# Expert layer of a gated cross-attention block: tiles in pairs, sixteen row buffers, two engines normalising

## The chip, the cores and the metric

The kernel runs on one core of a Trainium2 chip. The metric is the time of one execution on the device in microseconds (us), and the smaller the better. A core has TensorE (PE) for matmuls, with its weight loads shown apart (PEld), VectorE (DVE), ScalarE (ACT), GpSimd (POOL) and SyncE (SP). Each has its own stream of instructions, and they meet only at semaphores. Sixteen DMA engines move the data.

## The reference

Tokens are 64 x 128 = 8192 rows of 256 numbers. A cross-attention with 16 heads comes first, then an expert layer in which each token passes through one of 32 small networks, the one that its router picks:

```python
x = x + jnp.tanh(g_xattn[0]) * xattn(_layernorm(x), ctx_768, ...)
# expert layer, h = _layernorm(x), D = 256, H = 64, E = 32
routed_idx = jnp.argmax(h @ router_w.T + router_b, axis=-1)
y_e = relu(relu(h @ weights1[e] + bias1[e]) @ weights2[e] + bias2[e])
x = x + jnp.tanh(g_ffn[0]) * y_{routed_idx}
```

## The kernel before

**First part.** Sixteen groups of four batches go through attention in a software pipeline written out by hand (`schedule`, `step`). It also computes the router's choice and a place for each token, and POOL scatters each token's row to `expert_rows` in DRAM, sorted by expert. A row has 260 words: the token after attention, its scale and shift of the layer norm, its number. Nothing of this part is touched by the change but a few instructions at its start.

**Tables and fillers.** Then VectorE works out where each expert's rows begin and end. An expert's rows are cut into tiles of 128; so there are 64 + 32 = 96 tiles, the last of each expert partly filled. So that no tile holds rubbish, SP writes 128 filler rows behind each expert's end, 32 transfers in four groups of eight (`pad_rows`), from one small tile of zeros. The packed table `trow` holds the expert of each tile, four tiles to a word, and the first row of each tile.

**The tile loop.** Every engine runs over the 96 tiles in the same order, each with its own part (`fstep`), unrolled on PE, ACT and DVE:

- SP (L433 to L436) waits until the buffer is free (`f_out`), and loads a tile's 128 rows into one of the eight buffers `gt`. It sends the first eight tiles, then the fillers of the other three groups, and then waits for the second group of fillers (`pads_landed`) and goes on with tile 8.
- DVE `normed` (L1002): scale and shift of the 128 x 256 tile into `gn` (printed as `yin`).
- PE `moved` (L1290): two transposes into a bank `S`.
- ACT `moved_hi` (L744) rounds it to half precision, DVE `moved_lo` (L1008) takes the rest: so each number is kept as a sum of two halves.
- PE `hidden` (L1297, printed as the helper's L1177): six matmuls of 128 x 128 with the expert's first weights, which are two halves as well.
- ACT `hidden` (L750, L752): relu with the bias `b1c` of this expert, once as a half and once as a full number for the lower 64 rows; DVE `hidden_lo` (L1014) takes the difference.
- PE `output` (L1307 to L1309): a matmul of two rows that adds the second bias (`ones16` times `b2s`), and two with the second weights, 256 columns each.
- ACT `relu_out` (L759), then DVE `finish` (L1021, L1023): times the gate, plus the token, and a copy of the row's number.
- POOL `two_tiles` (L585 to L592), once for two tiles: a small carrying instruction (L463), then two scattered transfers to `out` (L590).

On PE one step does `moved` of tile t, `hidden` of tile t - 1 and `output` of tile t - 3. The weights of a tile stand at an address that depends on its expert. So PE, and ACT for `b1c`, load the packed word with the experts every fourth tile (`load_row`, L283) and work with registers before the matmuls. SP and POOL run the same loop with a counter in a register (`Fori`).

The banks, `gn`, `gx`, `hs` and `yr` are double; the results `yo` have eight places.

Of the kernel before, what the change touches and what calls it, by code (L numbers as in the profile page):

```python
# [29 lines left out]
ACT = mybir.ActivationFunctionType  # L30
# [29 lines left out]
BODY = 24  # L60
# [38 lines left out]
def build(nc, x, ctx_t, g2, wq, bq, wk, bk, wv, bv, wo, bo, rw, rb, w1, b1, w2, b2, out):  # L99
    es = ExitStack()  # L100
    with es:
# [38 lines left out]
        b1c = sb("b1c", [P, E])  # L140
        b2hl = sb("b2hl", [E, 2, D], F16)
# [46 lines left out]
        b2raw = ot_flat[0:E, 4 * P:4 * P + D]  # L188
        rw_raw = ot_flat[:, 6 * P:6 * P + KT * E].rearrange("p (k e) -> p k e", k=KT)
# [36 lines left out]
        gt = x2[:].rearrange("p a b n -> p (a b) n")  # L226
        yr = xn2[:, 0:2, :]
        ido = posn[:].rearrange("p b e -> p (b e)")[:, 0:NG].bitcast(U32)
        yo = [buf[:, b, :] for buf in (xin, xn) for b in range(GB)]
        gn = yin_flat[:, 0:2 * D].rearrange("p (g n) -> p g n", g=2)  # L230
        hr = yin_flat[:, 2 * D:2 * D + 2 * P].rearrange("p (g n) -> p g n", g=2)
        b2s = qstk[0:2, 0:2, :, :].rearrange("p a b n -> p (a b n)")
        gx = qs[:].rearrange("p a k t -> p (a k t)")[:, 0:4 * KT * P].rearrange("p (g a k t) -> p g a k t", g=2, a=2, k=KT)
        hs = ks[:].rearrange("p a k t -> p (a k t)")[:, 0:2 * P].rearrange("p (g t) -> p g t", g=2)
# [7 lines left out]
        gb_a gb_done row_in pool_set av_set b2_hi b2_lo b2_rows  # L242
# [7 lines left out]
        f_norm f_t f_hi f_lo f_h f_hs f_hr f_hlo f_y f_yr f_out f_carry""".split()  # L250
# [12 lines left out]
        t_in = [sem(f"t_in{n}") for n in range(NG)]  # L263
# [22 lines left out]
        def tiles_schedule(eng, fstep, lead, experts=(), scale=1):  # L286

            words, held = {}, {}  # L290

            def tiles(t):

                def get(d):
                    j = t + d
                    if not 0 <= j < TILES:
                        return None
                    if d in experts and j not in held:
                        held[j] = eng.snap(((words[j // PACK] >> (5 * (j % PACK))) & (E - 1)) * scale)
                    return (j, j % NG, j // NG, held.get(j))  # L300
                return get

            for t in range(-lead, TILES + 4):
                if experts and 0 <= t < TILES and t % PACK == 0:
                    words[t // PACK] = load_row(eng, 0, t // PACK, 1, E ** PACK - 1)[0]
                fstep(tiles(t))
# [3 lines left out]
        def _(sp):  # L310
# [21 lines left out]
            sp.dma_start(b1c[:, :], b1).then_inc(s_["bias_in"], 16)  # L332
            sp.dma_start(b2raw[:, :], b2).then_inc(s_["bias_in"], 16)
# [76 lines left out]
            for n in range(2):  # L410
                sp.dma_start(b2s[n:n + 1, :], b2hl[:, n, :]).then_inc(s_["b2_rows"], 16)
# [21 lines left out]
            def tile(n, lap, r):  # L433

                wait(sp, s_["f_out"], lap * NG + (n + 1 - NG))
                sp.dma_start(gt[:, n, :], rows[bass.ds(r, P), :]).then_inc(t_in[n], 16)  # L436

            def tiles_of(lap):

                for m in range(0, NG, NG // 2):  # L440
                    first = load_row(sp, 1, lap * NG + m, NG // 2, PADS)
                    for n in range(NG // 2):
                        tile(m + n, lap, first[n])
# [14 lines left out]
        def _(pool):  # L458
# [136 lines left out]
            with pool.Fori(0, TILES // NG) as it:  # L595
                for n in range(0, NG, 2):
                    two_tiles(n, it)
# [3 lines left out]
        def _(act):  # L601
# [159 lines left out]
            def fstep(at_):  # L761

                for d, stage in ((0, moved_hi), (-2, hidden), (-4, relu_out)):
                    t = at_(d)
                    if t is not None:
                        stage(t)
# [601 lines left out]
```

## Time and profile before

| | |
|---|---|
| median of 3 runs | 786.17 us (784.62 to 787.52) |
| the profiled execution | 789.68 us |
| its span in the profile | 787.8 us |
| share of the span: PE, DVE, ACT, POOL | 79%, 73%, 59%, 59% |
| mean granted clock of TensorE | 0.913 of full speed |

A line of the profile names the engine, the line of the kernel, the operation, its output and its inputs, its start in us from the span's start and its duration. What stands behind it in brackets is the idle time of the engine before it, and who ended it. Names are those of the memory, so one name can stand for several uses: `yin` is `gn`, `qs` is `gx`, `ks` is `hs`, `xn` is `yr` or half of `yo`. Register instructions are not counted as busy.

### The profile page before, as it was taken

What the parts mean: (1) busy time and instruction counts of PE and PEld (TensorE: products, weight loads), DVE (VectorE), ACT (ScalarE), POOL (GpSimd) and SP (SyncE); (2) the same over time, 40 slices, a digit from 0 to 9 for tenths busy, and PEclk for the clock granted to TensorE, in tenths of its full rate; (3) what the DMA queues carried; (4) which work ended last, traced back from release to release, by engine and by line L of the source; (5) the groups of instructions that cost most, each with busy time, mean ns of one, the idle gap of its engine ahead of it and who ended that gap; (6) DMA issues with size and microseconds to landing.
All of it is one profiled execution on the core that took longest, in us unless ns stands there. A gap on an engine that the chain in (4) does not pass through costs nothing.

```text
span 787.8 us, 22770 instructions
## 1 busy us (share of the span) xinstructions
PE 624.4 (79%) x7430; PEld 382.5 (49%) x7430; DVE 574.9 (73%) x1575; ACT 468.2 (59%) x996; POOL 461.5 (59%) x690
## 2 busy tenths in 40 slices
PE   1546899999999999999999998778324788888981
PEld 0323455665665665655655655555212454444540
DVE  2324778888888898898898887775542688888882
ACT  4232467667667667667667666556012588887882
POOL 3455446567767768768768754255421466666664
PEclk9976899999999999999999997999555599999896
DMA  4299577657758748758658636101045344444430
GB/s 128 86 184 205 128 198 191 150 156 192 166 163 196 169 158 198 160 163 203 154 175 197 157 115 116 56 30 57 27 140 168 116 141 135 142 140 131 128 97 0
DMA packets 77866, 110.55 MB, mean 140 GB/s; under 512 B 11558, under 2 KB 64443, under 8 KB 74688
## 3 DMA queue, kind: packets, MB, share of 16 engines
q1 hardware_dynamic: 70080, 92.23, 46.8%
q0 software_dynamic: 7680, 16.93, 6.3%
q8 instruction: 64, 1.05, 0.6%
q14 instruction: 42, 0.34, 0.1%
HBM read 70.68 MB, written 42.27 MB: 143 GB/s over the span
## 4 chain that ended last, share of the span: by engine, by line
PE 42%; issue 18%; DVE 16%; POOL 12%; ACT 6%; DMA 2%; SPq 1%; POOLq 1%; ACTq 0%; DVEq 0%
PE M L1177 11%; POOL out L590 8%; PE AV L1100 7%; PE S L1078 7%; PE M L1266 6%; DVE mx L815 5%; DVE xt L844 4%; DVE ot L922 3%; PE ST L1177 3%; POOL carry_p L463 2%; PE S L1205 2%; DMA w2r<-w 2%; ACT pt L643 2%; DVE st L886 2%; PE S L1249 1%
## 5 line engine op out<-in xcount | busy, mean ns | idle before, releaser
L815 DVE TENSOR_REDUCE mx<-S 128x4 f32<-128x512 f32 x256 | 170.9, 685 | 26.2 <-PE S L1078 24.4
L643 ACT ACTIVATE pt<-ST 128x512 f32<-128x512 f32 x256 | 150.3, 603 | 32.9 <-PE ST L1084 31.9
L1078 PE MATMUL S<-kstk,qstk 48*128 48x128 f16 x1024 | 102.6, 223 | 17.2 <-DVE mx L815 14.9
L1100 PE MATMUL AV<-pt,v 128*18 128x128 f32 x2048 | 104.6, 282 | 5.6 <-ACT pt L643 5.6
L1084 PE MATMUL ST<-qstk,kstk 49*128 49x128 f16 x1024 | 101.9, 221 | 0.5 <-ACT pt L643 0.5
L1078 PEld LDWEIGHTS S<-kstk,qstk 48*128 48x128 f16 x1024 | 58.6, 96 | 82.1 <-issue 47.6
L463 POOL TENSOR_TENSOR carry_p<-zero_e 128x1 f32<-128x1 f32 x97 | 23.0, 237 | 113.3 <-DVE posi L837 56.1
L1177 PE MATMUL ST<-qs,w1s 128*128 128x128 f16 x576 | 68.3, 241 | 9.0 <-issue 4.1
L569 POOL DMA_INDIRECT expert_rows<-x,posi x64 | 63.4, 991 | 17.2 <-issue 17.1
L744 ACT CAST qs<-S 128x256 f16<-128x256 f32 x96 | 35.7, 372 | 61.4 <-PE S L1290 60.1
L1290 PE MATMUL S<-ident,yin 128*128 128x128 f32 x192 | 42.9, 310 | 33.3 <-DVE yin L1002 25.4
L1177 PEld LDWEIGHTS ST<-qs,w1s 128*128 x576 | 44.0, 104 | 37.4 <-issue 29.5
L844 DVE TENSOR_TENSOR xt<-M,xt 128x512 f16<-128x512 f32 x64 | 43.4, 679 | 23.1 <-ACT xt L676 18.2
L590 POOL DMA_INDIRECT out<-xin,posn x48 | 49.1, 1024 | 18.4 <-issue 18.4
L1084 PEld LDWEIGHTS ST<-qstk,kstk 49*128 49x128 f16 x1024 | 57.7, 95 | 3.4 <-issue 1.7
L590 POOL DMA_INDIRECT out<-xn,posn x48 | 48.8, 1016 | 17.4 <-issue 17.2
L1177 PE MATMUL M<-xt,wq_s 128*128 128x512 f16 x192 | 52.6, 418 | 7.9 <-DVE xt L844 7.9
L1002 DVE TENSOR_SCALAR yin<-x 128x256 f32<-128x256 f32 x96 | 40.3, 420 | 25.1 <-DMA x<-expert_rows 24.8
L1266 PE MATMUL M<-wo_s,xt 128*128 128x256 f16 x384 | 46.0, 278 | 10.9 <-DVE xt L844 10.9
L1100 PEld LDWEIGHTS AV<-pt,v 128*18 128x18 f32 x2048 | 35.9, 96 | 34.2 <-ACT pt L643 10.1
L721 ACT CAST xt<-S 128x512 f16<-128x512 f32 x32 | 17.2, 589 | 53.9 <-PE S L1249 53.9
L681 ACT ACTIVATE qs<-M,bqk 128x512 f16<-128x512 f32 x32 | 22.0, 687 | 45.4 <-PE M L1177 45.4
(182 smaller groups left out, 1504.8 us busy)
## 6 DMA issues: line engine op xcount, KB each, us to landing
x<-expert_rows SPq DMA_DIRECT2D x96, 130.0 KB, 2.1
xin<-x SPq DMA_DIRECT2D x16, 512.0 KB, 7.9
yin<-ctx_t SPq DMA_DIRECT2D x16, 512.0 KB, 7.6
q_image<-qs SPq DMA_DIRECT2D x64, 128.0 KB
k_image<-ks SPq DMA_DIRECT2D x64, 128.0 KB
qstk<-q_image SPq DMA_DIRECT2D x32, 256.0 KB, 5.3
kstk<-k_image SPq DMA_DIRECT2D x32, 256.0 KB, 7.7
xres<-x SPq DMA_DIRECT2D x16, 512.0 KB, 6.4
```

The costliest lines, as they stand in the source:

```text
L569: g_.indirect_dma_start(out=rows[:, :], out_offset=bass.IndirectOffsetOnAxis(ap=posi[:, b:b + 1], axis=0), in_=x2[:, r.par, b, :], in_offs ...
L590: g_.indirect_dma_start(out=out, out_offset=bass.IndirectOffsetOnAxis(ap=ido[:, m:m + 1], axis=0), in_=yo[m], in_offset=None, bounds_check ...
L643: a_.activation(pt[:, c % NPT, :], ST[c % 2][:], ACT.Exp, scale=0.25 / (WS * WS)).then_inc(s_["exp_done"], 1)
L815: v_.reduce_max(mx[:, b, CH * cc:CH * cc + CH], S[(c + 1) % 2][:].rearrange("p (h t) -> p h t", h=CH), X).then_inc(s_["s_max"], 1)
L844: v_.tensor_tensor(dst, src, hi, ALU.subtract).then_inc(s_[done], 1)
L1002: v_.tensor_scalar(gn[:, n % 2, :], gt[:, n, 0:D], gt[:, n, D:D + 1], gt[:, n, D + 1:D + 2], ALU.mult, ALU.add).then_inc(s_["f_norm"], 1)
L1078: last = t_.matmul(S[(c + 1) % 2][:, cols], qstk[row:row + STACK, n1.tri, hp, tok], kstk[row:row + STACK, n1.tri, hp, tok], start=True, st ...
L1084: last = t_.matmul(ST[c % 2][:, cols], kstk[row:row + STACK + 1, g.tri, hp, tok], qstk[row:row + STACK + 1, g.tri, hp, tok], start=True, s ...
L1100: last = t_.matmul(AV[b % 2][32 * i:32 * i + VW, cc * P:(cc + 1) * P], v[:, g.tri, h:h + VW], pt[:, c % NPT, i * P:(i + 1) * P], start=Tru ...
L1177: last = t_.matmul(bank, w, m, start=(n == 0), stop=(n == len(pairs) - 1))
L1266: last = t_.matmul(M[b // 2][:, (b % 2) * D:(b % 2) * D + D], at[:, i, t, tok], wo_s[:, j, t, :], start=(t == 0 and n == 0 and b % 2 == 0) ...
L1290: last = t_.transpose(S[n % 2][:, k * P:(k + 1) * P], gn[:, n % 2, k * P:(k + 1) * P], ident[:])
```

## The change

The 96 tiles become 48 pairs, and each stage treats a pair in one step.

- A pair's transposes fill a whole bank `S` (512 columns). `moved_hi` and `moved_lo` work on 128 x 512 instead of 128 x 256, `relu_out` and `finish` too, `hidden_hi` and `hidden_lo` on 256 columns instead of 128.
- Of a pair, DVE normalises the first tile and ACT the second.
- The first bias is no longer ACT's: PE adds it with a matmul of two rows (`b1s` times `ones16`, L1311 of the changed kernel), one for each tile. With it the full-number copy `hr` and ACT's instruction for it are gone; `hidden_lo` reads the bank. ACT needs no expert numbers any more.
- PE loads two packed words every fourth pair.
- The rows have sixteen buffers instead of eight: the other eight lie in `v`, which is free by then.
- SP's and POOL's loops over tiles are written out. SP still sends all fillers, in the same order.
- One step of PE is `moved` of pair p, `hidden` of pair p - 1, `output` of pair p - 2.

```diff
+NT = 16
+PAIRS = TILES // 2
-        gt = x2[:].rearrange("p a b n -> p (a b) n")
+        gt = (x2[:].rearrange("p a b n -> p (a b) n"),
+              v[:].rearrange("p a n -> p (a n)")[:, 0:NG * ROW].rearrange("p (b n) -> p b n", b=NG))
...
+            def tiles_of(k):
+                for m in range(k * NG, k * NG + NG, NG // 2):
+                    first = load_row(sp, 1, m, NG // 2, PADS)
+                    for t in range(m, m + NG // 2):
+                        wait(sp, s_["f_out"], t // 2 + 1 - NT // 2)
+                        sp.dma_start(gt[t % NT // NG][:, t % NG, :], rows[bass.ds(first[t - m], P), :]
+                                     ).then_inc(t_in[t % NT], 16)
...
             tiles_of(0)
             for k in range(1, E // PADS_AT):
                 pad_rows(k)
-            for lap in range(1, E // NG):
-                pads_landed(lap)
-                tiles_of(lap)
-            with sp.Fori(E // NG, TILES // NG) as it:
-                tiles_of(it)
+            for k in range(1, TILES // NG):
+                if k < E // PADS_AT:
+                    pads_landed(k)
+                tiles_of(k)
...
+            def normed(p):
+                j, i, m, lap = p
+                act.wait_ge(t_in[(2 * j + 1) % NT], (2 * j + 1) // NT * 16 + 16)
+                wait(act, s_["f_t"], j + (-1))
+                a_.activation(gn[:, i, 1, :], gt[lap % 2][:, 2 * m + 1, 0:D], ACT.Identity,
+                              bias=gt[lap % 2][:, 2 * m + 1, D + 1:D + 2], scale=gt[lap % 2][:, 2 * m + 1, D:D + 1]
+                              ).then_inc(s_["f_norm1"], 1)
...
-                a_.activation(hs[:, n % 2, :], ST[n % 2][:, 0:P], ACT.Relu, bias=b1c[:, bass.ds(e, 1)],
-                              scale=1.0 / WS).then_inc(s_["f_hs"], 1)
-                a_.activation(hr[H:P, n % 2, :], ST[n % 2][H:P, 0:P], ACT.Relu, bias=b1c[H:P, bass.ds(e, 1)],
-                              scale=1.0 / WS).then_inc(s_["f_hr"], 1)
+                a_.activation(hs[:, i, :, :], ST[i][:, 0:2 * P].rearrange("p (u t) -> p u t", u=2), ACT.Relu
+                              ).then_inc(s_["f_hs"], 1)
...
             def fstep(at_):
-                for d, stage in ((1, normed), (0, moved_lo), (-2, hidden_lo), (-4, finish)):
+                for d, stage in ((1, normed), (0, moved_lo), (-1, hidden_lo), (-2, finish)):
...
+            def hidden(p):
+                j, i, m, lap = p
+                pe.wait_ge(s_["f_lo"], j + 1)
+                wait(pe, s_["f_hlo"], j + (-1))
+                for u in range(2):
+                    e = held[2 * j + u]
+                    bank = ST[i][:, u * P:(u + 1) * P]
+                    t_.matmul(bank, b1s[:, bass.ds(e, P)], ones16[:], start=True, stop=False)
+                    for n in range(KT * 3):
+                        k, (w, x_) = n // 3, THREE[n % 3]
+                        last = t_.matmul(bank, w1s[:, w, bass.ds(e + k * P, P)], gx[:, i, x_, u, k, :],
+                                         start=False, stop=(n == KT * 3 - 1))
+                last.then_inc(s_["f_h"], 1)
```

PE's stream in the tile loop, before: from the transposes of a tile to the last matmul of `hidden` of the tile before it. An `ISA` and a `REGISTER_ALU` here are register instructions.

```order
L1290 MATMUL S<-ident,yin 128x128 [waits f_lo,f_norm]
L1290 MATMUL S<-ident,yin 128x128
L1177 REGISTER_ALU [waits f_hr,f_lo]
L1177 REGISTER_ALU
L1177 ISA
L1177 MATMUL ST<-qs,w1s 128x128
L1177 ISA
L1177 MATMUL ST<-qs,w1s 128x128 x2
L1177 ISA
L1177 MATMUL ST<-qs,w1s 128x128
L1177 ISA
L1177 MATMUL ST<-qs,w1s 128x128 x2
```

The same place in the changed kernel, the second tile of a pair's `hidden` and the start of `output`:

```order
L1311 REGISTER_ALU x2
L1311 ISA
L1311 MATMUL ST<-ones,kstk 128x128
L1314 REGISTER_ALU
L1314 MATMUL ST<-qs,w1s 128x128
L1314 ISA
L1314 MATMUL ST<-qs,w1s 128x128 x2
L1314 ISA
L1314 MATMUL ST<-qs,w1s 128x128
L1314 ISA
L1314 MATMUL ST<-qs,w1s 128x128 x2
L1325 REGISTER_ALU [waits f_yr,f_hlo]
```

The second tile of a pair has no wait of its own and no transposes ahead of it; a two-row matmul (`ones,kstk`) with its register instructions has come in before the six.

SP's stream between the last filler and tile 8, before:

```order
L419 DMA expert_rows<-pad 128x260
L283 TENSOR_LOAD w1r [waits pads_done1]
L283 ISA x8
L436 ISA [waits f_out]
L436 DMA x<-expert_rows 128x260
```

and in the changed kernel:

```order
L413 DMA expert_rows<-pad 128x260
L285 TENSOR_LOAD w1r [waits pads_done1]
L285 ISA x8
L433 ISA
L433 DMA v<-expert_rows 128x260
```

The tile goes to the new buffers and waits for no result; it stands behind the same fillers.

## Rows read from the trace of the kernel before

**Rows 1.** Busy time in two stretches: PE, PEld, DVE, ACT, POOL, then clock, DMA.
```profile
614.00:630.00 16.00, 15.24 (x88) 9.60 (x88) 12.93 (x43) 11.80 (x32) 8.88 (x12) 0.58 0.39 116
630.00:706.00 76.00, 66.10 (x486) 37.65 (x486) 67.64 (x221) 63.95 (x176) 50.79 (x67) 1.00 0.47 139
```

**Rows 2.** Timeline of SP's transfers: start, us until the last is issued, count.
```profile
589.77 20.16 SPq L419 DMA_DIRECT2D expert_rows<-pad  x24
611.56 1.41 SPq L436 DMA_DIRECT2D x<-expert_rows  x3
```

**Rows 3.** Timeline of PE, the first transposes behind that (tile 8).
```profile
614.16 0.69 PE L1290 MATMUL S<-ident,yin 128*128 128x128 f32 x2 [15.21 <-DVE yin L1002]
```

**Rows 4.** Timeline of PE, a tile at half clock.
```profile
618.19 0.64 PE L1290 MATMUL S<-ident,yin 128*128 128x128 f32 x2
618.62 0.85 PE L1177 MATMUL ST<-qs,w1s 128*128 128x128 f16 x6
619.40 0.39 PE L1307 MATMUL AV<-qstk,ones 2*128 x1
619.72 0.39 PE L1308 MATMUL AV<-w2s,ks 128*128 x1
...
620.12 0.63 PE L1290 MATMUL S<-ident,yin 128*128 128x128 f32 x2
```

**Rows 5.** Timeline of PE, a round of four tiles at full clock, and one tile.
```profile
650.63 0.41 PE L1290 MATMUL S<-ident,yin 128*128 128x128 f32 x2 [0.46 <-DVE qs L1008]
...
656.68 0.27 PE L1309 MATMUL AV<-w2s,ks 128*128 x1
657.40 0.41 PE L1290 MATMUL S<-ident,yin 128*128 128x128 f32 x2 [0.44 <-DVE qs L1008]
657.82 0.69 PE L1177 MATMUL ST<-qs,w1s 128*128 128x128 f16 x6
658.44 0.27 PE L1307 MATMUL AV<-qstk,ones 2*128 x1
658.64 0.28 PE L1308 MATMUL AV<-w2s,ks 128*128 x1
658.76 0.27 PE L1309 MATMUL AV<-w2s,ks 128*128 x1
658.87 0.38 PE L1290 MATMUL S<-ident,yin 128*128 128x128 f32 x2
```

**Rows 6.** Load of the experts' word on PE: ns least, median, most.
```profile
L283 PEldq TENSOR_LOAD <-w1r x21: 297/302/527, 621.4 to 762.2; - x21
```

**Rows 7.** Timeline of PE, the shortest tile, near the end (tiles 93 and 94).
```profile
764.61 0.38 PE L1290 MATMUL S<-ident,yin 128*128 128x128 f32 x2
...
765.99 0.39 PE L1290 MATMUL S<-ident,yin 128*128 128x128 f32 x2
```

**Rows 8.** Groups of instructions: busy us, mean ns of one, idle before, releasers.
```profile
L1002 DVE TENSOR_SCALAR yin<-x 128x256 f32<-128x256 f32 x44 | 18.7, 424 | 0.4 <-DMA x<-expert_rows 0.3
...
L844 DVE TENSOR_TENSOR xt<-M,xt 128x512 f16<-128x512 f32 x62 | 42.0, 679 | 19.2 <-ACT xt L676 18.2 <-ACT xt L693 1.0
...
L846 DVE SCALAR_TENSOR_TENSOR qs<-M,bqk,qs 128x512 f16<-128x512 f32 x32 | 23.8, 744 | 9.1 <-ACT qs L681 9.1
...
L744 ACT CAST qs<-S 128x256 f16<-128x256 f32 x44 | 16.3, 371 | 8.1 <-PE S L1290 7.3
...
L643 ACT ACTIVATE pt<-ST 128x512 f32<-128x512 f32 x256 | 150.3, 603 | 32.9 <-PE ST L1084 31.9
```

**Rows 9.** Timeline of POOL in the tile loop.
```profile
655.58 1.04 POOL L590 DMA_INDIRECT out<-xin,posn  x1 [0.43 <-issue]
656.93 0.98 POOL L590 DMA_INDIRECT out<-xin,posn  x1 [0.30 <-issue]
658.05 0.28 POOL L463 TENSOR_TENSOR carry_p<-zero_e 128x1 f32<-128x1 f32 x1 [0.15 <-DVE posn L1023]
```

**Rows 10.** Timeline of DVE, a tile that comes late.
```profile
714.41 0.62 DVE L1002 TENSOR_SCALAR yin<-x 128x256 f32<-128x256 f32 x1 [1.30 <-DMA x<-expert_rows]
```

More of the change, by code:

```diff
@@ L59 @@
 NG = 8
-BODY = 24
+NT = 16
+PAIRS = TILES // 2
 NOBODY = 1 << 20
@@ L284, in load_row, with tiles_schedule, pairs @@
                                                             min_val=0, max_val=top)[1]
-        def tiles_schedule(eng, fstep, lead, experts=(), scale=1):
-            words, held = {}, {}
-            def tiles(t):
+        def tiles_schedule(fstep, lead):
+            def pairs(p):
                 def get(d):
[L295 to L300, printed above, removed]
-                return get
[L303 to L306, printed above, removed]
+                    j = p + d
+                    return (j, j % 2, j % (NG // 2), j // (NG // 2)) if 0 <= j < PAIRS else None
+                return get
+            for p in range(-lead, PAIRS + 3):
+                fstep(pairs(p))
         @block.sync
@@ L757, in relu_out @@
+            def relu_out(p):
+                j, i, m, lap = p
                 act.wait_ge(s_["f_y"], j + 1)
                 wait(act, s_["f_out"], j + (-1))
-                a_.activation(yr[:, n % 2, :], AV[n % 2][:, 0:D], ACT.Relu, scale=1.0 / WS).then_inc(s_["f_yr"], 1)
+                a_.activation(yr[:, i, :, :], AV[i][:].rearrange("p (u n) -> p u n", u=2), ACT.Relu,
+                              scale=1.0 / (WS * WS)).then_inc(s_["f_yr"], 1)
             def fstep(at_):
[L763 to L766, printed above, removed]
@@ L768, in _ @@
-            tiles_schedule(act, fstep, lead=0, experts=(-2,))
+                for d, stage in ((1, normed), (0, moved_hi), (-1, hidden_hi), (-2, relu_out)):
+                    p = at_(d)
+                    if p is not None:
+                        stage(p)
+            tiles_schedule(fstep, lead=1)
         @block.vector
@@ L1303, in output @@
+            def output(p):
+                j, i, m, lap = p
                 pe.wait_ge(s_["f_hlo"], j + 1)
                 wait(pe, s_["f_yr"], j + (-1))
[L1305 to L1309 removed]
@@ L1311, in fstep @@
-            def fstep(at_):
-                t0, t1, t3 = at_(0), at_(-1), at_(-3)
-                if t0 is not None:
-                    moved(t0)
-                if t1 is not None:
-                    hidden(t1)
-                if t3 is not None:
-                    output(t3)
-            tiles_schedule(pe, fstep, lead=0, experts=(-1, -3), scale=D)
+                for u in range(2):
+                    cols = bass.ds(held[2 * j + u], D)
+                    bank = AV[i][:, u * D:(u + 1) * D]
+                    t_.matmul(bank, ones16[:], b2s[:, cols], start=True, stop=False)
+                    t_.matmul(bank, hs[:, i, u, :], w2s[:, 0, cols], start=False, stop=False)
+                    last = t_.matmul(bank, hs[:, i, u, :], w2s[:, 1, cols], start=False, stop=True)
@@ new lines, in output @@
+                last.then_inc(s_["f_y"], 1)
+            def fstep(at_):
+                p0, p1, p2 = at_(0), at_(-1), at_(-2)
+                if p0 is not None:
+                    if p0[0] % 4 == 0:
+                        for n, word in enumerate(load_row(pe, 0, p0[0] // 2, 2, E ** PACK - 1)):
+                            words[p0[0] // 2 + n] = word
+                    moved(p0)
+                    experts(p0[0])
+                if p1 is not None:
+                    hidden(p1)
+                if p2 is not None:
+                    output(p2)
```

152 lines of the change are left out of this document (71 added, 81 removed).

## The prediction

> **What bounds the kernel now.** I read first the busy time by stretches. In the tile loop at full clock [rows 1] no engine is full, and three are close: of 76.00 us DVE works 67.64, PE 66.10, ACT 63.95. Such a table doesn't tell who leads, so the next view is PE's timeline [rows 5]. There the loop has a beat of four tiles: 650.63 to 657.40, 6.77 us, that is 3.39 us for two tiles. Three tiles in four follow one another without a hole: 657.40 to 658.87, 1.47 us. Before the fourth there is a hole, 656.68 to 657.40, 0.72 us where the same step otherwise takes 0.11 (658.76 to 658.87): PE reads the packed word, 0.30 us for the load alone [rows 6], and works on it. The shortest tile of all takes PE 1.38 us [rows 7]; so of the 1.47 some 0.09 is waiting for ACT and DVE. The loop thus has two bounds that take turns: PE with its words, and ACT and DVE, which then have to catch up.
>
> Ahead of the loop stands another bound. SP issues 24 fillers over 20.16 us from 589.77 and can load tile 8 only at 611.56 [rows 2]; PE has nothing to do for 15.21 us and starts again at 614.16 [rows 3]. The clock is then at its lower level (1.2 GHz): 0.58 on the mean over 614 to 630 means 13.4 us at 0.5 and the rest at 1, so it rises at about 627.4 [rows 1]. There a tile takes 618.19 to 620.12, 1.93 us [rows 4].
>
> **The change, part by part.**
>
> Buffers. The eight new ones don't help over the hole, since tile 8 stands behind the same 24 fillers on SP: its load still goes out at 611.56. Pair 4 needs tile 9 too, and three loads take 1.41 us to issue [rows 2], so the restart slips by some 0.6 us, to 614.8. What the buffers can save is a late tile: once the queue is ahead by eight more tiles, the 1.30 us that DVE waited at 714.41 [rows 10] should not come back, nor the lower clock behind it. The whole of this I take from the difference between the mean and the beat: from 614.16 to 765.99 [rows 3, 7] the kernel before needs 151.8 us for tiles 8 to 94.
>
> DVE. For two tiles now: 0.42 for one normalisation, 0.68 for a subtraction at 512 columns, about 0.48 for `hidden_lo` (the 0.74 of the three-operand form at 512 columns, less 256 columns at 0.96 a ns), 0.74 for `finish` and a short copy [rows 8]. That is below 2.6 us. ACT: 0.37 and a bit for its normalisation, 0.60 at 512 columns twice, 0.38 for `hidden_hi`: 2.0 us [rows 8]. Before, they were busy for 3.0 and 2.9 us in two tiles (their shares of [rows 1] times 3.39). So neither sets the beat any longer, and their waits fall out of PE's 1.47. The waits that are new: PE waits for ACT's normalisation, and behind `relu_out` of the step before ACT has this (0.4), `moved_hi` (0.60), then DVE `moved_lo` (0.68): 2.3 us with `relu_out` itself, against a step of 3.24 and the next transposes, after which `hidden` wants the pair. Hand-overs included, over 1 us is left.
>
> PE for a pair at full clock, from [rows 5]:
> - four transposes and the registers before `hidden`: 0.42 for two, and twice 0.11 more: 0.64;
> - twice six matmuls: 2 x 0.62 = 1.24;
> - two new two-row matmuls: the step from the old one to a 128-row matmul takes 0.20 at 256 columns, at 128 columns 0.05 less: 2 x 0.15 = 0.30;
> - registers before the second tile's `hidden`, which nothing covers: between 0 and the 0.20 that the first has beyond its transposes (0.42 - 0.22): 0.10;
> - `output` twice: 2 x (0.20 + 0.12 + 0.11) = 0.86; between the two a change from 128 rows to two, 0 to 0.09 (0.20 - 0.11): 0.05;
> - less the waits that go, 2 x 0.09 = 0.18.
>
> Together 3.01. The words: one hole of 0.72 - 0.11 = 0.61 in four tiles becomes one in eight, but for two words. The load (0.30 [rows 6]) comes once, the 0.31 behind it twice: 0.92 in four pairs, 0.23 for each. The bounds are 0.61 and 1.22, 0.15 and 0.31 a pair. The beat is **3.24 us a pair** against 3.39. The two parts that people would expect to matter, shorter work of DVE and ACT, are worth only what PE leaves: 0.15 us a pair.
>
> At half clock the array itself fills the time, so a pair costs the 2 x 1.93 of before, the two-row matmuls (0.32 less 0.11 for the missing columns, twice: 0.42 [rows 4]) and 0.1 for registers: 4.4 us.
>
> POOL. Its pair is 0.28 + 0.43 + 1.04 + 0.30 + 0.98 and 0.15 to the next: 3.18 us, and DVE released it even then [rows 9]; 3.03 without that. It fits into 3.24, barely. SP only issues; written-out loops take registers from SP and POOL, which is worth nothing, as neither leads.
>
> The end. After the last pair's transposes there follow two more steps and POOL's two transfers; a pair comes out in bigger pieces than a tile. I add 0.5 us. The start (a bias more to scale, one DMA more ahead of the fillers, both while SP waits anyway) costs nothing that ends late.
>
> **Sum.** Restart at 614.8, 13.2 us at the lower clock make 3.0 pairs (13.2 / 4.4), until 628.0. Pair 47 is 40 pairs on: 628.0 + 40 x 3.24 = 757.6, where before tile 94 stood at 765.99. The gain is 8.4, less 0.5: 7.9 us. Against the profile's own execution, with a span of 787.8 and a time of 789.68, that is 779.9 and 781.8. The median of the runs is 786.17, 3.5 below the profiled execution; I take the difference from the median: **778.3 us**. Each 0.1 us in the beat is 4 us: the time is 648.7 + 40 x beat.
>
> A rule speaks against this sum. Rows first: six matmuls of `hidden` take 0.62, 0.10 us each [rows 5]. The Trainium skill, "TensorE: Matmul & The Clock Gate", section "Back-to-back issue gap", has about 81 ns for a weight load and matmul at 128 columns in a sustained stream. By it the twelve would take 0.97 instead of 1.24, and the beat would be 2.97, below what POOL needs. The trace disagrees with it so far, and in my reading of the order it is the register instructions between the matmuls that make the difference; they are all still there.
>
> **Rivals.**
> - *PE needs less, POOL leads.* If PE's own instructions run ahead behind the four transposes, so that register work is covered (0.10, 0.05 and part of 0.30 fall away), its beat is below 3.1 and POOL's 3.03 to 3.18 sets it. At 3.1 the time is 772.7. For it speaks that at half clock the registers are fully covered: the two transposes to `hidden` take 0.43 there, no more than at full clock [rows 4, 5]. Against it, that at full clock they never are. The Trainium skill's 81 ns would give just this.
> - *PE stays as slow as it was.* PE now has more register instructions in a pair, not fewer, and if the 0.09 was no waiting and the second word costs a whole hole, the beat is 3.01 + 0.18 + 0.31 = 3.50, or 3.39 with one of these: 784.3 at 3.39, 788.7 at 3.50. That is about no change.
> - *Slower: the two-row matmuls.* Each tile now passes four times between 128 rows and two, before only twice. If each passage empties the array and the weight load can't be sent ahead, as the 0.32 against 0.20 at the two clocks hints, and the address registers are then waited for as well, 0.09 more at each of the four new passages of a pair brings 3.24 to 3.60: 792.7. It decides from a beat of 3.44. For it: the step 0.20 against 0.12 is in every tile [rows 5]. Against it: it is small there, and I have counted it once already.
> - *The change doesn't do what it says.* Sixteen buffers may not carry anything, because SP falls behind at the loads or a late transfer is late for another reason. The late tiles would then stay; before, 151.8 us are 13.2 at half clock (3.4 pairs) and 39.6 pairs at 3.39 (134), so all lateness is worth some 4 us at most. That makes 782, still inside the range, and has no case of its own.
>
> **How the numbers follow.** A measurement of this kernel can tell a change of about 0.5% (3.9 us) from none: that is a beat below 3.34 or above 3.54. I give the forecast (3.16 to 3.34) 0.46, POOL leading 0.19, PE as slow as before (3.34 to 3.54) 0.22, the two-row passages 0.13. Faster 0.65, same 0.22, slower 0.13. The range must leave out no more than the slow rival and a little: from POOL's 3.03 (769.9) to 3.50 (788.7), so 770 to 788.5.
>
> **What would show it.** Right: the beat of PE, from one load of words to the next, is near 13.0 us for four pairs; DVE and ACT are busy for 60 to 75% in it; PE's holes are those after the load; the stop before tile 8 is as long as before; no transfer of a tile is waited for later. Wrong: POOL without a gap and DVE waiting for its transfers to land (POOL leads); six matmuls longer than 0.62 or steps above 0.15 after the two-row ones (slow rival); a PE that waits for `normed` on ACT (a chain I took to have slack); or the lower clock in a later stretch, where a pair costs 4.4 us instead of 3.24.

## The result and the profile after

| | before | changed |
|---|---|---|
| median of 26 runs each, in turn on one chip | 787.56 us (784.62 to 794.75) | 798.47 us (775.49 to 826.80) |
| median in a second session (11 and 6 runs) | 786.98 us (785.33 to 794.00) | 799.75 us (790.83 to 817.55) |
| the profiled execution, its span | 789.68, 787.8 us | 791.76, 790.0 us |
| its mean granted clock | 0.913 | 0.882 |

The first session gives the ratio 0.9906 (95%: 0.987 to 0.9942), which is about 780 us and close to my 778.3. This ratio compares only the runs of each kernel that lie near its own fastest, and of the changed kernel those are four of 26. The second session gives 1.0109 (1.0052 to 1.0167). So the forecast is met by the executions in which TensorE's clock stays up, and the usual execution is some 11 us slower than before. That spread belongs to the changed kernel, since the kernel before ran in between and spread by 10 us only. It goes with the clock: 775.49 us at a mean granted clock of 0.918, 798.01 at 0.871, 826.80 at 0.817.

The busy time of the changed kernel by stretches; columns as in [rows 1].

```profile
617.00:644.00 27.00, 25.76 (x138) 15.03 (x138) 14.55 (x32) 12.51 (x26) 11.37 (x17) 0.50 0.45 131
644.00:689.00 45.00, 41.83 (x348) 25.63 (x346) 33.08 (x74) 28.99 (x59) 33.84 (x44) 0.99 0.51 150
689.00:723.00 34.00, 34.00 (x186) 19.92 (x185) 16.76 (x37) 14.56 (x30) 16.98 (x24) 0.51 0.38 115
723.00:771.00 48.00, 45.66 (x388) 28.57 (x387) 36.12 (x80) 30.91 (x63) 36.54 (x48) 1.00 0.39 118
```

Here is the story of the case. DVE and ACT are far from full now (73% and 64% in the second row), as forecast. But the clock (the last figure but two) is at its lower level for 27 us behind the restart instead of 13.2, and again for 34 us in the middle of the loop, where PE works without any hole. No long stop stands ahead of that second stretch, but a small one does: the clock falls at 688.4, right behind PE's hole at the load of the words.

```profile
688.19 0.89 PE L1301 MATMUL S<-ident,yin 128*128 128x128 f32 x4 [0.80 <-issue]
```

The loop's other holes of this kind have 0.70 to 0.82 us of idle time, and the clock stayed up behind each of them. So the hole is where the clock falls, but it is no reason why it falls this time, nor why it stays down.

SP's transfers and PE's restart, against [rows 2] and [rows 3]:

```profile
592.08 20.99 SPq L413 DMA_DIRECT2D expert_rows<-pad  x24
614.70 5.36 SPq L433 DMA_DIRECT2D v<-expert_rows  x8
```

```profile
617.32 1.50 PE L1301 MATMUL S<-ident,yin 128*128 128x128 f32 x4 [15.25 <-DVE yin L999]
```

The stop is as long as before (15.25 against 15.21 us). All of it lies 2.3 us later (592.08 against 589.77). That is the spread from one execution to the next: in another profile of the changed kernel (the first experiment below) the same transfers start at 587.38.

A pair at the lower clock, against the tile of [rows 4]:

```profile
623.13 1.06 PE L1301 MATMUL S<-ident,yin 128*128 128x128 f32 x4
...
626.06 0.39 PE L1325 MATMUL AV<-qstk,ones 2*128 x1
626.38 0.39 PE L1326 MATMUL AV<-w2s,ks 128*128 x1
626.56 0.42 PE L1327 MATMUL AV<-w2s,ks 128*128 x1
626.92 0.39 PE L1325 MATMUL AV<-qstk,ones 2*128 x1
...
627.64 1.06 PE L1301 MATMUL S<-ident,yin 128*128 128x128 f32 x4
```

From 623.13 to 627.64 it takes 4.51 us (forecast: 4.4). Read the starts, since the durations overlap. A second bias, two rows high, to the matmul behind it: 626.06 to 626.38, 0.32. The step back to two rows: 626.56 to 626.92, 0.36. One matmul of 128 rows in a stream of its like takes 0.21 here at 256 columns. So both steps, into a two-row matmul and out of it, take longer than the columns. A pair now has four two-row matmuls. The version further down in which all four are 128 rows high needs 3.71 us, and (4.51 - 3.71) / 4 is 0.20 us for each.

A round at full clock, against [rows 5]:

```profile
651.48 0.63 PE L1301 MATMUL S<-ident,yin 128*128 128x128 f32 x4 [0.76 <-issue]
...
660.06 0.60 PE L1301 MATMUL S<-ident,yin 128*128 128x128 f32 x4
660.60 0.23 PE L1311 MATMUL ST<-ones,kstk 2*128 2x128 f16 x1
660.75 0.51 PE L1314 MATMUL ST<-qs,w1s 128*128 128x128 f16 x6
661.20 0.22 PE L1311 MATMUL ST<-ones,kstk 2*128 2x128 f16 x1
...
661.79 0.28 PE L1325 MATMUL AV<-qstk,ones 2*128 x1
...
662.66 0.27 PE L1327 MATMUL AV<-w2s,ks 128*128 x1
663.63 0.63 PE L1301 MATMUL S<-ident,yin 128*128 128x128 f32 x4 [0.70 <-issue]
```

Four pairs take 651.48 to 663.63, 12.15 us: a beat of 3.04, where I had 3.24. The six matmuls of `hidden` go in 0.45 (660.75 to 661.20) instead of 0.62. The hole at the words is 0.97 (662.66 to 663.63). The load of two words takes this, where one took 0.30 [rows 6]:

```profile
L285 PEldq TENSOR_LOAD <-w1r x10: 536/538/555, 633.8 to 758.5; - x10
```

POOL, against [rows 9], and what DVE waits for behind the restart, against [rows 10] (engine, line, who released it; us in total, times, longest):

```profile
650.20 0.22 POOL L453 TENSOR_TENSOR carry_p<-zero_e 128x1 f32<-128x1 f32 x1
...
652.99 0.22 POOL L453 TENSOR_TENSOR carry_p<-zero_e 128x1 f32<-128x1 f32 x1
```

```profile
DVE xn L1020 <- ACT xn L755: 19.9, 22, 1.5
...
DVE qs L1005 <- ACT qs L742: 3.2, 8, 1.3
```

POOL needs 2.79 us for a pair (650.20 to 652.99), not 3.03 to 3.18. In my reading that is because the registers of its counted loop are gone; no run tests it. ACT is the only one that DVE waits for (these are the first and the last of four such rows). No transfer of a tile is in the list; in the kernel before, DVE waited for four, besides the one of the long stop.

### The profile page after: what moved, and what is told of

Read it like the earlier page. It is cut to its first block, busy times and chain, and to the rows that moved or that the text cites. A ratio compares the mean times of both kernels' runs of the same rounds, so it can differ in the third digit from the quotient of the medians.

```text
span 790.0 us, 21689 instructions
## 1 busy us (share of the span) xinstructions
PE 640.5 (81%) x7526; PEld 393.6 (50%) x7526; DVE 536.9 (68%) x1335; ACT 423.0 (54%) x805; POOL 458.7 (58%) x690
## 4 chain that ended last, share of the span: by engine, by line
PE 59%; DVE 16%; issue 6%; ACT 6%; SPq 5%; DMA 4%; POOL 3%; POOLq 0%; ACTq 0%; DVEq 0%
PE M L1176 11%; PE S L1077 7%; PE AV L1099 7%; PE ST L1314 6%; PE M L1265 6%; DVE mx L812 5%; DVE xt L841 4%; PE S L1301 3%; DVE ot L919 3%; PE AV L1326 3%; PE AV L1325 3%; PE ST L1176 2%; PE ST L1311 2%; PE S L1204 2%; DMA w2r<-w 2%
## 5 line engine op out<-in xcount | busy, mean ns | idle before, releaser
L453 POOL TENSOR_TENSOR carry_p<-zero_e 128x1 f32<-128x1 f32 x97 | 20.0, 206 | 119.7 <-DVE posn L1022 61.8
L1314 PE MATMUL ST<-qs,w1s 128*128 128x128 f16 x576 | 61.6, 253 | 0.1
L1301 PE MATMUL S<-ident,yin 128*128 128x128 f32 x192 | 37.7, 329 | 28.6 <-DVE yin L999 22.9
L580 POOL DMA_INDIRECT out<-xn,posn x48 | 51.1, 1065 | 16.1 <-issue 16.1
L755 ACT ACTIVATE xn<-AV 128x512 f32<-128x512 f32 x48 | 28.7, 597 | 40.6 <-PE AV L1327 40.6
L1265 PEld LDWEIGHTS M<-wo_s,xt 128*128 128x128 f16 x384 | 37.1, 99 | 19.8 <-issue 14.8
L1314 PEld LDWEIGHTS ST<-qs,w1s 128*128 x576 | 40.9, 111 | 9.3 <-issue 0.2
```

The costliest lines, as they stand in the source:

```text
L580: g_.indirect_dma_start(out=out, out_offset=bass.IndirectOffsetOnAxis(ap=ido[:, m:m + 1], axis=0), in_=yo[m // 2][:, m % 2, :], in_offset= ...
L1265: last = t_.matmul(M[b // 2][:, (b % 2) * D:(b % 2) * D + D], at[:, i, t, tok], wo_s[:, j, t, :], start=(t == 0 and n == 0 and b % 2 == 0) ...
L1301: last = t_.transpose(S[i][:, col:col + P], gn[:, i, u, k * P:(k + 1) * P], ident[:])
L1314: last = t_.matmul(bank, w1s[:, w, bass.ds(e + k * P, P)], gx[:, i, x_, u, k, :], start=False, stop=(n == KT * 3 - 1))
```

## The experiments

Two theories stand against each other. A: each two-row matmul between others of 128 rows costs time on the way in and out (a passage), and such matmuls keep or bring TensorE's clock down. B: the stop behind the fillers and the holes at the words do it, whatever the height. Times are medians; the runs were made in three sessions, in each of which the kernel before ran beside them and gave 785.6 to 787.9 us. A mean clock is that of one whole execution.

**The changed kernel again.**

> The changed kernel once more, beside the others on the same chip. Theory A (two-row matmuls): each two-row matmul empties the array before and behind it, the changed kernel has four such passages a tile instead of two, and PE stays or falls at the lower clock because of them. Theory B (stops): the lower clock comes from the stop behind the fillers and from the holes at the packed words, whatever the matmuls' height. Both expect here what the first profile showed: a pair in about 3.04 us at full clock and 4.5 us at the lower one, two stretches at the lower clock in the loop, a mean granted clock of 0.86 to 0.90 and 780 to 805 us.

799.75 us, mean clock 0.841 to 0.887 in all six. Two stretches of the profiled one:

```profile
613.00:655.00 42.00, 40.82 (x237) 23.98 (x237) 22.99 (x51) 20.68 (x43) 19.88 (x27) 0.57 0.43 125
...
690.00:750.00 60.00, 60.00 (x328) 35.34 (x326) 30.00 (x67) 26.15 (x54) 28.91 (x40) 0.52 0.36 106
```

The lower clock stands behind the restart and in the middle of the loop again, for longer still (0.57 on the mean over 42 us, 0.52 over 60). So the first profile was no accident of one execution. The second stretch lasts from 686.5 to 747.9, and it too begins right behind a hole of 0.80 us at the words (PE goes on at 686.44).

**Without the first bias on PE.** The result then lacks this bias.

```diff
-                    t_.matmul(bank, b1s[:, bass.ds(e, P)], ones16[:], start=True, stop=False)
...
-                                         start=False, stop=(n == KT * 3 - 1))
+                                         start=(n == 0), stop=(n == KT * 3 - 1))
```

> The changed kernel without the two-row matmuls of the first bias (this leaves the first bias out of the result); everything else stays. Theory A: the stretch at the lower clock behind the restart is back at about 13 us, there is none later, a pair at the lower clock takes 3.9 us and the mean granted clock is 0.91 or more: 3.4 pairs at 3.9 and 39.6 at 2.95 are 130 us from the restart on instead of 151, so some 20 us below the changed kernel as profiled, about 770, and the runs agree within a few us. Theory B: the stretches at the lower clock stay as long as they were (27 and 34 us) and the runs spread as widely; the pairs alone get shorter, 15.7 at 3.9 and 27.3 at 2.95 are 142 us, 9 us less, about 782, at a mean clock of 0.88.

765.00 us (761.08 to 767.54), mean clock 0.912 to 0.928. That is 35 us less than the changed kernel for 96 matmuls less, more than either theory gave. The clock behaves as A says, but for one dip of 3.4 us at 631.8, behind a hole at the words. This run can't tell the height of the matmuls from their mere number, so the next ones do.

**Both biases 128 rows high.**

```diff
-        ones16 = sb("ones16", [2, P], F16)
+        ones16 = sb("ones16", [P, P], F16)
-        b2s = qstk[0:2, 0:2, :, :].rearrange("p a b n -> p (a b n)")
-        b1s = kstk[0:2, 0:2, :, :].rearrange("p a b n -> p (a b n)")
+        b2s = qstk[0:P, 0:2, :, :].rearrange("p a b n -> p (a b n)")
+        b1s = kstk[0:P, 0:2, :, :].rearrange("p a b n -> p (a b n)")
...
+            a_.activation(b2s, w1s[:, 0, :], ACT.Copy, scale=0.0).then_inc(s_["tall"], 1)
+            a_.activation(b1s, w1s[:, 0, :], ACT.Copy, scale=0.0).then_inc(s_["tall"], 1)
```

(SP copies the two real rows in behind these.) I call this the tall version.

> The changed kernel with both bias matmuls 128 rows high instead of two: the rows below the second hold zeros, so it computes the same. It has as many matmuls as the changed kernel, but none of two rows. Theory A: no passage is left; a pair at the lower clock takes at most the 3.86 of two tiles before plus two matmuls of 0.11, 4.1 us instead of 4.5, a pair at full clock 2.9, the clock rises again after 13 us or sooner, no later stretch at the lower clock, about 770 us, mean clock 0.91 or more. Theory B, or that it is the number of matmuls and not their height: as the changed kernel within 4 us, and as wide a spread.

771.81 us (770.44 to 774.15), ratio 0.9799 (0.9766 to 0.9831), mean clock 0.919 to 0.931. The same number of matmuls, the same results, 28 us less than the changed kernel, and a spread of 4 us. PE right behind its restart:

```profile
616.09 0.28 PE L1316 MATMUL ST<-ones,kstk 128*128 128x128 f16 x1 [0.80 <-DVE qs L1010]
...
619.80 0.31 PE L1316 MATMUL ST<-ones,kstk 128*128 128x128 f16 x1
619.91 0.59 PE L1319 MATMUL ST<-qs,w1s 128*128 128x128 f16 x6
```

A pair at the lower clock is 616.09 to 619.80, 3.71 us, and at 620.0, in the six matmuls behind it, the clock rises. A round at full clock in the same kernel, and a hole two rounds on:

```profile
652.97 0.63 PE L1306 MATMUL S<-ident,yin 128*128 128x128 f32 x4 [1.05 <-issue]
...
657.22 0.65 PE L1319 MATMUL ST<-qs,w1s 128*128 128x128 f16 x6
657.81 0.27 PE L1330 MATMUL AV<-qstk,ones 128*128 x1
...
665.40 0.63 PE L1306 MATMUL S<-ident,yin 128*128 128x128 f32 x4 [1.49 <-issue]
...
689.91 0.63 PE L1306 MATMUL S<-ident,yin 128*128 128x128 f32 x4 [1.32 <-issue]
```

At full clock nothing is gained: the round takes 12.43 us (652.97 to 665.40), against 12.15. The six matmuls are back at 0.59 (657.22 to 657.81); register instructions on PE set the pace there, in my reading. So the whole gain of this version lies in the lower clock: less time at it, and shorter pairs there. Its holes at the words (1.03 to 1.49) are longer than the changed kernel's. The clock dips within 2 us behind two of these ten, at 630.3 (hole of 1.38) and at 691.8 (1.32), but it is back after 3.4 us each time, where the changed kernel stayed down for 34 and 61 us.

**Two more passages in the kernel before, and their counterpart.** The same matmul at the same place, once two rows high and once 128:

```diff
+                t_.matmul(M[1][:, 0:P], b2s[:, bass.ds(e, P)], ones16[:], start=True, stop=True)
```

```diff
+                t_.matmul(M[1][:, 0:P], w1s[:, 0, bass.ds(e, P)], w1s[:, 1, 0:P], start=True, stop=True)
```

> The kernel before with one more two-row matmul in each tile, into a bank that nobody reads, ahead of hidden: the two passages that the change adds, without pairs, without the second packed word and with eight buffers. Theory A: the tile at the lower clock takes 2.25 us instead of 1.93, the stretch at the lower clock behind the restart becomes 25 us or more or returns later, mean clock below 0.90, 800 us or more. Theory B: mean clock 0.91 as before; each tile that PE leads is at most 0.15 longer, three in four of 88, so 787 to 797 us and no wider spread.

> The kernel before with one more matmul in each tile, as in the run with two more passages, at the same place and into the same unused bank, but 128 rows high instead of two. Theory A (the height): hidden's six become seven of 0.11, a tile at the lower clock takes 2.04 us (1.93 and 0.11) instead of 2.25, the clock is at its lower level for about as long as before (13 to 20 us in the loop), mean clock 0.90 or more, 787 to 795 us. If any further matmul does what the two-row one did, the clock stays low and the time comes to 820 us or more.

Two rows: 830.68 us (829.36 to 834.50), ratio 1.0547 (1.051 to 1.0583). 128 rows: 786.46 us, ratio 1.0004 (0.9976 to 1.0031). First the two-row one over the loop and one of its tiles, then the other.

```profile
613.00:765.00 152.00, 152.00 (x811) 89.15 (x810) 106.97 (x338) 100.60 (x271) 76.75 (x102) 0.50 0.36 106
```

```profile
614.04 0.63 PE L1290 MATMUL S<-ident,yin 128*128 128x128 f32 x2
...
615.57 0.39 PE L1308 MATMUL AV<-qstk,ones 2*128 x1
...
616.29 0.63 PE L1290 MATMUL S<-ident,yin 128*128 128x128 f32 x2
```

```profile
613.00:765.00 152.00, 134.19 (x1066) 77.61 (x1064) 135.43 (x444) 129.41 (x355) 101.63 (x133) 0.99 0.45 130
```

```profile
614.90 0.63 PE L1290 MATMUL S<-ident,yin 128*128 128x128 f32 x2
615.33 0.31 PE L1297 MATMUL M<-w1s 128*128 128x128 f16 x1
...
616.21 0.28 PE L1308 MATMUL AV<-qstk,ones 2*128 x1
```

The tile with two rows takes 2.25 us (614.04 to 616.29), to the hundredth what A gave, and the clock does not rise once in 152 us. It was down from 585 on already, through the first eight tiles, in which it rises for 3 to 8 us in most of the other profiles. With 128 rows the way from the transposes to `output` is 1.31 instead of 1.53 us at the lower clock, and then the clock is up, 3.4 us behind the restart. That is sooner than the 13 to 20 us that I expected. This pair of runs is the cleanest of the study: the same number of matmuls, the same fillers and the same loads of words, and 44 us apart. The stop is even shorter in the slow one (12.41 against 14.82 us), and PE has no hole in it at all, as the array covers the registers there. So B alone can't explain the long stretches: the clock stays down without any hole.

**Two-row matmuls side by side.**

```diff
+                for u in range(2):
+                    t_.matmul(ST[i][:, u * P:(u + 1) * P], b1s[:, bass.ds(held[2 * j + u], P)], ones16[:],
+                              start=(u == 0), stop=False)
...
+                    t_.matmul(AV[i][:, u * D:(u + 1) * D], ones16[:], b2s[:, bass.ds(held[2 * j + u], D)],
+                              start=(u == 0), stop=False)
```

> The changed kernel with the two-row matmuls of a pair side by side: both first biases, then the twelve of hidden; both second biases, then the four of output. Their number and height stay (four a pair), the changes between 2 and 128 rows fall from eight to four a pair. If it is the change of height that costs, about 0.2 us for each way there and back at the lower clock (0.32 against 0.11), a pair there takes 4.1 us instead of 4.5, and the clock behaves as without the first bias's matmuls: 25 us or less behind the restart, nothing or little later, 770 to 778 us. If a matmul of two rows costs by itself, wherever it stands, the pair stays at 4.5 and the time at about 800 us.

780.24 us (777.66 to 784.02), ratio 0.9894 (0.9856 to 0.9932), mean clock 0.896 to 0.904. A pair at the lower clock:

```profile
620.58 1.06 PE L1301 MATMUL S<-ident,yin 128*128 128x128 f32 x4
621.57 0.39 PE L1309 MATMUL ST<-ones,kstk 2*128 2x128 f16 x2
...
624.65 1.06 PE L1301 MATMUL S<-ident,yin 128*128 128x128 f32 x4
```

4.07 us (forecast 4.1): it is the change of height that costs, not the two-row matmul. The clock went another way than I wrote: besides the stretch behind the restart (16 us) there are six short ones at the lower level all through the loop, of 3.5 to 13.5 us. Each of the six begins within 2 us behind a hole at the words. A window of 20 us:

```profile
660.00:680.00 20.00, 18.55 (x128) 12.88 (x125) 11.41 (x26) 10.35 (x22) 12.13 (x16) 0.67 0.41 127
```

The time is 2 us above the range that I gave.

**The kernel before with its bias 128 rows high.** The edit of `b2s` and `ones16` above, alone.

> The kernel before with its one two-row matmul a tile made 128 rows high, the rows below holding zeros; nothing in pairs, eight buffers. It asks how much of the gain of the tall version belongs to the height and how much to the pairs. Theory A: a tile at the lower clock takes 1.73 us instead of 1.93 and the clock rises earlier or dips less, mean clock 0.92 or more; at full clock DVE and ACT keep the beat of 6.77 us for four tiles, so only 3 to 7 us are gained: 780 to 784. Theory B: the same clock and the same time as before, 787.

785.25 us (783.87 to 787.75), ratio 0.9965 (0.994 to 0.9989), mean clock 0.917 to 0.929. That is 1 us above what A gave. The height alone is worth 3 us where DVE and ACT hold PE back anyway. Of the 15 us by which the tall version beats the kernel before, some 12 come only together with the pairs.

**Fillers by two engines.** ACT sends 16, SP the first eight and, behind tile 15, the last eight.

```diff
-            for k in range(1, E // PADS_AT):
-                pad_rows(k)
             for k in range(1, TILES // NG):
+                if k == 2:
+                    pad_rows(3)
...
+            for k in (1, 2):
...
+                        act.dma_start(rows[bass.ds(r, P), :], pad[:, :]).then_inc(pads_done[k], 16)
```

> The changed kernel with the fillers sent by two engines: ACT sends the groups two and three (16 transfers) while it has nothing else to do, SP the first ahead of tile 0 and the fourth behind tile 15. The two-row matmuls stay. The stop ahead of tile 8 should shrink from 18 us to under 5. Theory A (two-row matmuls keep the clock down, the stop doesn't): long stretches at the lower clock stay in the loop, a pair takes 4.5 us there, the mean clock is below 0.89, and the time falls by no more than the stop, to 785 to 792 us. Theory B (the stop brings the clock down): PE runs at full clock nearly throughout the loop, 46 pairs at 3.04 from about 592 are 140 us, 755 to 765 us at a mean clock above 0.92.

> Both together: bias matmuls of 128 rows and fillers sent by ACT and SP. The stop is 17.9 us in the tall version; with it under 5, 12 to 14 us less than its 771.8: 758 to 760 us if nothing else becomes late, 765 if the loads of tiles 8 to 15 and 16 fillers share the DMA engines and both get slower, or if SP's last eight fillers (6 us) bring a late tile. Mean clock 0.93. Both theories expect the same here; it is the best version that the runs so far point to.

In the changed kernel: 790.77 us, from 760.59 to 806.93, no stop ahead of tile 8, and this:

```profile
591.00:623.00 32.00, 30.63 (x171) 18.50 (x169) 15.41 (x33) 14.74 (x30) 10.55 (x15) 0.52 0.55 163
...
659.00:721.00 62.00, 62.00 (x333) 36.31 (x333) 31.11 (x69) 26.47 (x55) 30.52 (x43) 0.50 0.37 111
```

The stop is gone and 62 us at the lower clock stand in the middle of the loop, with PE busy in every one of them. They begin right behind a hole of 0.84 us at the words (PE goes on at 658.98), the longest of the kernel's holes there. So the long stop isn't needed for a long stretch. Of the 15 to 18 us of the stop (15.25 above), 9 are won, against the 799.75 us of another session and with six runs that lie 46 us apart. One of the six runs escaped (760.59 us at 0.923); what decides it from run to run stayed open. In the tall version the same edit gives 755.11 us (752.86 to 757.16), ratio 0.9575 (0.9536 to 0.9614): 17 us less, a little more than expected.

**Eight buffers.** `NT = 8` in the tall version.

> The tall version (771.8 us) with eight tile buffers instead of sixteen. My prediction has the buffers worth at most 4 us, through late tiles only: 772 to 776, the stop ahead of tile 8 as long (18 us), and DVE waiting now and then for a tile to land. The rival: they were needed for the pairs, since a pair gives back two buffers at once and the loads of the next eight then start behind finish; DVE would wait for tiles in every lap, 12 laps by 1 us, 784 us.

908.12 us (906.95 to 909.21), ratio 1.1556 (1.1507 to 1.1605). Waits over the loop, and DVE in it:

```profile
ACT yin L739 <- DMA x<-expert_rows: 183.1, 42, 5.6
...
DVE yin L1004 <- DMA x<-expert_rows: 100.2, 42, 3.4
```

```profile
695.02 0.41 DVE L1004 TENSOR_SCALAR yin<-x 128x256 f32<-128x256 f32 x1 [2.31 <-DMA x<-expert_rows]
...
701.21 0.41 DVE L1004 TENSOR_SCALAR yin<-x 128x256 f32<-128x256 f32 x1 [2.20 <-DMA x<-expert_rows]
```

A pair takes 6.19 us, the way of one load and of what then frees the next buffers, in a ring. The rival had the mechanism and was off by a factor of ten in its price: the wait comes in every pair (42 times), not once a lap. Eight buffers hold four pairs, and from the normalisation to `finish` of a pair three more steps begin. So the sixteen buffers, which I had priced by the late tiles of before, are what makes the pairs possible. The mean clock is 0.810 to 0.819 here, with PE idle in every pair and no two-row matmul in the loop.

**Both tiles normalised by VectorE**, in the tall version.

> The tall version with both tiles of a pair normalised by VectorE. DVE then has 0.41 us more a pair: 0.75, 0.16, 0.82, 0.69 and 0.43 are 2.85 of a beat of 3.11 us. If PE's own instructions set the beat, as I read it, the time stays within 3 us of 771.8. If DVE was the second bound all along, behind hand-overs, a pair between the words' holes goes from 2.66 to 2.85 or more, 7 to 10 us in all: 780 us.

773.45 us (771.40 to 776.62). Within 3 us of 771.81: the second normaliser is worth nothing that shows here.

**All words ahead of the loop**, with tall biases and split fillers.

```diff
+            for m in range(0, TILES // PACK, 4):
+                for n, word in enumerate(load_row(pe, 0, m, 4, E ** PACK - 1)):
+                    words[m + n] = word
...
-                    if p0[0] % 4 == 0:
-                        for n, word in enumerate(load_row(pe, 0, p0[0] // 2, 2, E ** PACK - 1)):
-                            words[p0[0] // 2 + n] = word
```

> The tall version with split fillers (755.1 us), and PE loads all 24 packed words ahead of the loop, where it has nothing to do, instead of two every fourth pair. The holes of 1.5 us at the words go, 11 of them. If PE's sequencer sets the beat alone, that is 16 us less, less up to 4 us that the 24 words cost ahead of tile 0: 741 to 745. If POOL takes the lead (0.21 and two transfers of 1.0 with 0.46 between, 2.66 us a pair, and up to 2.8), the pairs between can't get shorter and 40 pairs at 2.75 instead of 3.11 give 14 us: 741 to 744 as well, with POOL without a gap. If registers run short and each use costs more, 750 or above.

741.69 us (738.45 to 747.94), ratio 0.9446 (0.9396 to 0.9495): the best version, 5.5% below before. POOL in it:

```profile
645.07 0.21 POOL L454 TENSOR_TENSOR carry_p<-zero_e 128x1 f32<-128x1 f32 x1
645.45 0.99 POOL L581 DMA_INDIRECT out<-xin,posn  x1 [0.16 <-issue]
646.75 1.05 POOL L581 DMA_INDIRECT out<-xin,posn  x1 [0.30 <-issue]
647.82 0.21 POOL L454 TENSOR_TENSOR carry_p<-zero_e 128x1 f32<-128x1 f32 x1
```

POOL takes 2.75 us a pair (645.07 to 647.82) with no gap but its own issue (0.16, 0.30), and PE the same. Now it leads, or the two are even; which of them can't be told from this run. With the holes at the words gone, the clock doesn't fall again in the loop behind its rise at 616.0. The changed kernel without these holes was not run, so that its falls start at the holes is seen in each of its profiles, but that they cause them is not shown.

## Why the prediction came out as it did

The profiled execution can be put together by the prediction's own terms. From the restart at 617.32 to the last pair's transposes at 768.39 it has 151.1 us for 43 pairs. 27 and 34 us at the lower clock are 13.6 pairs at 4.50, and the other 29.4 at 3.04 are 89.4 us: 150.6 together. I had that point at 757.6, 10.8 us earlier. The terms:

- **The lower clock: 15.5 us too little, and the step that failed.** It is "Restart at 614.8, 13.2 us at the lower clock make 3.0 pairs": I took the stretch of before over, as if the clock didn't depend on what is put on PE. It was 61 us and 13.6 pairs, 10.6 pairs at 1.46 us each. The prediction named a later stretch as a sign of its being wrong, with the price of a pair in it (4.4 us), and gave it no case, no length and no chance of its own. With the 34 us of this execution its own terms would have read: 7.7 pairs at 1.16 us more each, 9 us, about 787.
- **The beat at full clock: 8 us too much.** 3.04 instead of 3.24, and the difference is in PE's own part, 2.82 for 3.01 (12.15 less the hole of 0.86 beyond the usual 0.11, by four). The pair that starts at 660.06 has 2.71 (to 662.77, 0.11 behind its last matmul's start): the six matmuls twice 0.45 instead of 0.62, the transposes with their registers 0.54 instead of 0.64, nothing for the registers ahead of the second tile, where I had 0.10, and `output` 0.98 instead of 0.91. Against that stand the 0.18 for waits, which I had taken off and should not have. In my reading the common cause of the gains is that PE's register instructions run ahead while the array is held up by the two-row matmuls. The tall version, with its 0.59 for six, fits that, but no run shows it by itself. The words were right in sum (0.86 for four pairs, forecast 0.92) and wrong in their parts, since the load doubles with the second word (0.54 against 0.30).
- **The rule** about the spacing of matmuls ("TensorE: Matmul & The Clock Gate", section "Back-to-back issue gap", of the Trainium skill) was the better guide for the array: 0.45 for six are 75 ns each, near its 81. My objection, that the trace disagreed, seems to have taken the pace of the register instructions for the array's. The first rival's beat (below 3.1) came true with it; its condition, that registers be covered, held in part, and POOL with 2.79 didn't have to lead for it.
- **The lower-clock pair** was right to 0.1 us (4.50 against 4.4), the stop right to 0.04.
- **The restart** came 2.5 us later than I had, 2.3 of it from before the stop, by the spread between executions.
- **DVE and ACT** have room, as forecast (73% and 64%). The wait for ACT's normalisation did not appear in the loop, and giving both tiles to DVE changed nothing.
- **The late tiles** didn't return. But I had asked only what the buffers add to the kernel before; without them the pairs cost 136 us.
- **The slower rival** had the right object and the wrong price. It said that the two-row passages cost 0.09 us each in the beat. At full clock they cost no more than I had counted already. What they cost is at the lower clock, 0.2 us a matmul, and above all the clock itself. The two-row matmuls are what decides most executions, and 0.13 was too small a chance for that.

The number 778.3 thus stands near the fastest runs for a mixed reason: of two errors of opposite sign, 15.5 and 8 us in the profiled execution, the larger shrinks as the clock stays up. That they nearly cancel in those runs is luck. At a mean clock of 0.900 instead of 0.882 the lower level lasts 28 us less (0.018 / 0.5 of 785 us), and each of them costs 0.32 us (1.46 of 4.50), 9 us in all: 791.76 becomes 782.6, and the runs at 0.900 took 780.25 and 781.71. The typical run, at 798, lies outside my range of 770.0 to 788.5.

## What to carry to other kernels

Before a small matmul (a bias of two rows, say) is added to a stream of full ones, look at the start times around one of its kind in the trace: if the steps into and out of it are longer than the columns take, it costs more than its size. Here it cost more at the lower clock than at the full one, and it decided for how long the stream stayed at the lower one. Padding it with zero rows to the height of its neighbours cost nothing that shows in the time and was worth 28 us; where the rows can't be padded, such matmuls can stand side by side (780 instead of 800 us here). A size that is copied from the trace of before (how long the clock is down, how long a tile buffer lives) needs its own question: does the change touch what sets it?

## What the runs showed of the hardware that I had not expected

- TensorE's granted clock can stay at 1.2 GHz for 152 us while PE has no idle time at all, and stood at 2.4 GHz in a kernel with one matmul of 128 rows in the place of one of two. The Trainium skill, "TensorE: Matmul & The Clock Gate", section "HAM oscillation — how this bites in real kernels", looks for the cause of such swings in gaps in which PE idles. The traces here bear it out in part. Every fall in the middle of the changed kernel's loop stands right behind a hole of 0.80 to 0.84 us, the tall version dips behind holes of 1.38 and 1.32 us, and with eight buffers, where PE idles in every pair, that version has a mean clock of 0.81. But gaps don't say how long the clock is down: 3.4 us behind a hole in the tall version, 34 to 62 us with two-row matmuls, and the kernel with no hole at all in its loop never gets the full clock there. What about a change of height does this was not settled. That it is not the number of matmuls, nor the long stop, the runs show.
- A matmul of two rows between others of 128 costs about 0.2 us beyond its columns at the lower clock (0.32 and 0.36 where 0.21 is usual), and two side by side cost it once.
- Loading one packed word into PE's registers takes 0.30 us, two 0.54, and in the tall version between 0.54 and 0.89.
- The clock's path differs between executions of one program and one input: from 760.59 to 806.93 us for the changed kernel with split fillers on the same chip, in turn with a kernel that stays within 10 us.
